# The eighth destination one-hot of each round made by GpSimd

### Which function is being tuned?

```python
src, dst = (edge_index[0], edge_index[1])
agg = jax.ops.segment_sum(x[src], dst, num_segments=N)
h = (1.0 + eps) * x + agg
```

### Which lines change?

Each pair one-hot with j = 7 of a round is made by GpSimd, with the same operation on the same tiles; VectorE makes the other seven. GpSimd does this in the program in which it signals the room: it makes the one-hot of the following round ahead of the room signals of the present one. New semaphores tie the two: `last_hot` tells TensorE that GpSimd's one-hot is there, and VectorE that `keyslot` may be written over; `keys_slotted` tells GpSimd that new keys are in it. The second signal of VectorE in a round comes behind its seventh one-hot. The remaining lines of the diff, left out here, let `tails_set` and `sorted_back` stand in for two semaphores used once.

```diff
@@ -675,10 +675,29 @@
             link.leave(NR)
 
             pool.wait_ge(sem("plan_moved"), 176)
-            with pool.Fori(0, AROUNDS // 4) as i:
-                for n in load_counts(POOL_, room_i[:, bass.ds(i * 8, 8)], 1, NV // 2 + 4):
-                    pool.wait_ge(sem("windows_taken"), n)
-                    pool.sem_inc(sem("has_room"), 1)
+            def last_pair_hot(k, u):
+                q = u * STRIDE + STRIDE - 1
+                pool.wait_ge(sem("pair_summed"), STRIDE * k + STRIDE)
+                pool.sem_inc(sem("taken"), 1)
+                g_.tensor_scalar(pair_hot[q], iota_w, keyslot[:, q:q + 1], None, ALU.is_equal).then_inc(sem("last_hot"), 1)
+
+            def signal_room(i, more):
+                rooms = load_counts(POOL_, room_i[:, bass.ds(i * 8, 8)], 1, NV // 2 + 4)
+                for u in range(4):
+                    if u < 3:
+                        last_pair_hot(4 * i + u + 1, u + 1)
+                    elif more:
+                        pool.wait_ge(sem("keys_slotted"), i + 2)
+                        last_pair_hot(4 * i + 4, 0)
+                    for n in rooms[2 * u:2 * u + 2]:
+                        pool.wait_ge(sem("windows_taken"), n)
+                        pool.sem_inc(sem("has_room"), 1)
+
+            pool.wait_ge(sem("keys_slotted"), 1)
+            last_pair_hot(0, 0)
+            with pool.Fori(0, AROUNDS // 4 - 1) as i:
+                signal_room(i, True)
+            signal_room(AROUNDS // 4 - 1, False)
...
@@ -1181,6 +1200,8 @@
                         if j % 4 == 0:
                             pe.wait_ge(sem("has_room"), 2 * k + j // 4 + 1)
                             pe.wait_ge(sem("pairs_hot"), 2 * k + j // 4 + 2)
+                        if j == STRIDE - 1:
+                            pe.wait_ge(sem("last_hot"), k + 2)
                         mm(psum[:, bass.ds(regs[j], WC)], low_hot8[u][:, :, j], pair_hot[u * STRIDE + j],
                            start=False, stop=True, skip_group_check=True).then_inc(sem("pair_summed"), 1)
...
@@ -1830,20 +1851,23 @@
 
             dve.wait_ge(sem("keys_copied"), 2 * -(-AG // 4))
             dve.sem_inc(sem("pair_summed"), ARING)
+            dve.sem_inc(sem("last_hot"), 1)
             dve.sem_inc(sem("pairs_hot"), 1)
             with dve.Fori(0, AROUNDS // 4) as i:
                 link.enter(i, 1)
                 dve.wait_ge(sem("pairs_hot"), 8 * i + 1)
+                dve.wait_ge(sem("last_hot"), 4 * i + 1)
                 then(v.tensor_copy(keyslot, win_key[:, bass.ds(i * ARING, ARING)]))
+                dve.sem_inc(sem("keys_slotted"), 1)
                 for u in range(4):
                     k = 4 * i + u
                     dve.wait_ge(sem("pair_summed"), STRIDE * k + STRIDE)
                     v.tensor_tensor(low_hot8[u], iota_l8, low_key[:, bass.ds(k * STRIDE, STRIDE)].unsqueeze(1)
                                     .to_broadcast([P, P, STRIDE]), ALU.is_equal)
-                    for j in range(STRIDE):
+                    for j in range(STRIDE - 1):
                         q = u * STRIDE + j
                         last = v.tensor_scalar(pair_hot[q], iota_w, keyslot[:, q:q + 1], None, ALU.is_equal)
-                        if j % 4 == 3:
+                        if j in (3, STRIDE - 2):
                             last.then_inc(sem("pairs_hot"), 1)
             link.leave(AROUNDS // 4)
```

More of the change, by code:

```diff
@@ L393, in _ @@
             SP_ = mybir.EngineType.SP
-            sp.wait_ge(sem("order_tail"), 1)
+            sp.wait_ge(sem("tails_set"), 1)
             sp.dma_start(order_a[0:P - 1, :], dst[0:(P - 1) * NT].rearrange("(p j) -> p j", j=NT)).then_inc(sem("order_loaded"), 16)
@@ L403, in _ @@
                              a.rearrange("(a b) -> a b", a=FULLE)).then_inc(sem("edges_copied"), 16)
-            sp.wait_ge(sem("tails_set"), 3)
+            sp.wait_ge(sem("tails_set"), 4)
             for p, t in ((dst_p, tail_d), (src_p, tail_z), (typ_p, tail_z)):
@@ L432, in _ @@
                 sp.wait_ge(sem("last_loaded"), 16)
-                sp.dma_start(last_i, dst_p[:, P - 1:P].rearrange("t o -> o t")).then_inc(sem("last_sorted"), 16)
+                sp.dma_start(last_i, dst_p[:, P - 1:P].rearrange("t o -> o t")).then_inc(sem("sorted_back"), 16)
             whole = (NT - 1) // P
@@ L1228, in _ @@
             DVE_ = mybir.EngineType.DVE
-            v.memset(order_a[P - 32:P, NT - TAIL:NT], PADNODE).then_inc(sem("order_tail"), 1)
+            v.memset(order_a[P - 32:P, NT - TAIL:NT], PADNODE).then_inc(sem("tails_set"), 1)
             v.memset(tail_d, PADNODE).then_inc(sem("tails_set"), 1)
@@ L1327, in _ @@
                 srt_link.leave(NT)
-                dve.wait_ge(sem("last_sorted"), 16)
+                dve.wait_ge(sem("sorted_back"), 64)
             dve.wait_ge(sem("last_loaded"), 16)
```

### What did one profiled run look like?

The page is one execution under the profiler, slowest core; times in us unless marked ns, Lnnn a source line. Parts: engine busy times, 40 slices in busy tenths (PEclk is TensorE's granted clock), DMA queues, the critical chain, the costliest instruction groups (busy, mean ns, idle before and its releaser), DMA issues.

```text
span 4276.3 us, 86917 instructions
## 1 busy us (share of the span) xinstructions
PE 3276.5 (77%) x21739; PEld 2234.1 (52%) x21740; DVE 2980.8 (70%) x9415; ACT 1256.3 (29%) x1916; POOL 1812.6 (42%) x1814
## 2 busy tenths in 40 slices
PE   3996888888887888888888853885666666599993
PEld 2763656565555656556555543663444344355551
DVE  2356877677777777777777776679999999823334
ACT  1550111111111111111111110227988888600005
POOL 2006677777777777777777753320000000000000
PEclk9997778878888887887888875658999999899996
DMA  4334333333333333333333320002222222444431
GB/s 110 121 131 126 95 109 110 110 111 109 110 109 110 111 110 109 110 110 110 109 110 111 110 60 17 0 0 83 113 113 113 113 113 113 188 191 195 194 158 30
DMA packets 180959, 465.50 MB, mean 109 GB/s; under 512 B 71955, under 2 KB 101885, under 8 KB 178640
## 3 DMA queue, kind: packets, MB, share of 16 engines
q0 software_dynamic: 82336, 223.26, 17.9%
q1 hardware_dynamic: 91690, 236.03, 14.4%
q10 hardware_dynamic: 6720, 4.22, 0.5%
HBM read 335.70 MB, written 130.13 MB: 109 GB/s over the span
## 4 chain that ended last, share of the span: by engine, by line
POOL 35%; PE 26%; DVE 20%; issue 15%; ACT 1%; DVEq 1%; DMA 1%; POOLq 0%; SPq 0%; ACTq 0%
POOL arena L615 34%; PE psum L1199 10%; DVE arena L1845 10%; DVE work L1841 3%; PE psum L1184 3%; PE psum L946 2%; PE psum L1145 1%; PE psum L1008 1%; PE psum L950 1%; PE psum L938 1%; PE psum L1138 1%; PE psum L958 1%; PE psum L1147 1%; DVEq L380 1%; PE psum L1056 1%
## 5 line engine op out<-in xcount | busy, mean ns | idle before, releaser
L615 POOL DMA_INDIRECT arena<-kvtab,work x1664 | 1631.3, 980 | 741.5 <-issue 506.3
L1008 PE MATMUL psum<-Qsplit,work 128*128 x5028 | 684.7, 250 | 223.7 <-DVE work L1576 159.4
L689 ACT ACTIVATE work<-psum 128x784 f16<-128x784 f32 (+4 forms) x972 | 702.5, 738 | 477.5 <-PE psum L997 275.3
L1056 PE MATMUL psum<-work 128*128 128x136 f32 x3360 | 748.6, 360 | 18.7 <-issue 9.2
L1184 PE MATMUL psum<-arena,work 128*128 128x392 f16 x2400 | 510.7, 344 | 279.5 <-DVE arena L1845 193.9
L1008 PEld LDWEIGHTS psum<-Qsplit,work 128*128 128x128 bf16 x5028 | 497.9, 100 | 415.9 <-issue 278.2
L1056 PEld LDWEIGHTS psum<-work 128*128 128x128 f32 x3360 | 576.2, 239 | 127.3 <-DVE acc L1561 84.7
L1845 DVE TENSOR_SCALAR arena<-arena,keyslot 128x392 f16<-128x392 f16 x2400 | 579.9, 313 | 0.0
L1561 DVE TENSOR_TENSOR acc<-psum,acc 128x136 f32 x1680 | 485.9, 289 | 119.7 <-PE psum L1056 88.0
L1576 DVE TENSOR_TENSOR work<-arena,psum 128x512 f32<-128x512 f32 x416 | 274.4, 679 | 420.9 <-DMA arena<-kvtab,work 415.4
L1184 PEld LDWEIGHTS psum<-arena,work 128*128 128x128 f16 x2400 | 319.4, 144 | 470.7 <-issue 452.9
(11 more groups left out here) (332 smaller groups left out, 2724.5 us busy)
## 6 DMA issues: line engine op xcount, KB each, us to landing
adj_d<-work SPq DMA_DIRECT2D x112, 784.0 KB, 3.3
work<-adj_d SPq DMA_DIRECT2D x8, 5488.0 KB, 16.1
arena<-adj_d SPq DMA_DIRECT2D x8, 5488.0 KB, 16.0
arena<-kvtab,work POOLq DMA_INDIRECT x1664
kvtab<-work SPq DMA_DIRECT2D x49, 512.0 KB
list_d<-work SPq DMA_DIRECT2D x420, 4.5 KB
work<-reset_d SPq DMA_DIRECT2D x104, 64.0 KB
work<-rec_d SPq DMA_DIRECT2D x105, 56.0 KB
```

Source lines behind the costliest of these rows:

```text
L615: return pool.indirect_dma_start(to, None, table, bass.IndirectOffsetOnAxis(ap=idx, axis=0))
L689: return act.activation(to, of, ACT.Copy, **kw)
L1008: last = mm(bank[Q_BANK[q]][:, j * P:(j + 1) * P], hotT[:, t * P:(t + 1) * P], Qsplit[:, bass.ds(regs[t] * (3 * P) + part * P, P)], start= ...
L1056: mm(bank[5 + t % RING // 2][:, t % 2 * 256:t % 2 * 256 + SUMW], hot_step((u + 1) % 2, t), rows3[:, t, 0:SUMW], start=True, stop=True).the ...
```

### How fast was the old version?

| | |
|---|---|
| median of 3 runs | 4281.6 us (4272.08 to 4283.43) |
| the profiled execution's own time | 4278.09 us |
| its span in the profile | 4276.3 us |
| mean granted TensorE clock | 0.848 |
| busy: TensorE, VectorE, ScalarE, GpSimd | 77%, 70%, 29%, 42% of the span |
| count matrix: first and last pair one-hot | 2908.6 and 3692.6 us |

### What happened to the run time?

Change in run time: +2.3%.

The kernel with the change took 4379.2 us (median of 4 runs, 4375.95 to 4381.71) against 4282.3 us before: 97 us slower, a ratio of 1.0231 with a 95% interval of 1.0214 to 1.0249. The prediction was 4350 us, between 4225 and 4425.

A forecast was written before the change was run, and what follows sets the result against it. VectorE was taken to bound the count-matrix stage: 300 rounds, each losing about 0.48 us against 0.242 saved, give +72 us, +68 after a few hide in waits, so 4350 us, between 4225 and 4425.

The forecast's parts named there:

- a GpSimd operation of 0.5 to 0.8 us: Count-matrix stage: the time assumed for each one-hot made by GpSimd, one per round, 300 in all.
- a hold of VectorE for most of that operation: Count-matrix stage: each GpSimd one-hot should hold VectorE for most of its 0.5 to 0.8 us.
- the 0.1 us of VectorE's fixed cost: Count-matrix stage: some 0.1 us of VectorE's fixed cost runs on during each hold and is subtracted from the loss.
- VectorE bounds the stage: While the count matrix is built, VectorE sets the pace: no idle time before its pair one-hots, 2,326 in 760 us.
- 73 us come off VectorE: Count-matrix stage: one one-hot of eight leaves VectorE, 0.242 us in each of 300 rounds, 73 us if nothing else happened.
- VectorE would lose about 0.48 us per GpSimd operation: Count-matrix stage: each GpSimd one-hot costs VectorE about 0.48 us against 0.242 saved; over 300 rounds, +72 us.
- a few us would hide in waits for room: Count-matrix stage: a few of the +72 us are hidden in waits for room, leaving +68.
- the way to the other side: 16-bit one-hots do not exclude each other; 73 us come off, hand-over and ScalarE return a few: 4218 us; faster: chance 0.22.

### Why was the prediction right, and which of its steps missed?

The main cause: while GpSimd makes its one-hot, VectorE's pair one-hots are held up, 0.53 us for each one that GpSimd makes (666.6 us for 2,100 one-hots, against 507.4 at their old 0.242 us each, over 300 GpSimd operations). The one-hot taken off VectorE saves 0.242 us. VectorE is the engine that sets the stage's pace, so 300 x 0.29 = 87 us go onto the end, and about 15 us of extra idle time on VectorE with them. Measured: 97 us slower, 4379.2 against 4282.3 us. Of the 15 us of extra idle time none is spent waiting for another engine; they come from the semaphore wait and the signal that the change added to VectorE's program around the copy of the keys. Three runs show the main cause: with 8 columns in place of 392 on GpSimd and every wait kept, the kernel took 4250.4 us, 31 us less than before; with 196 columns 4302.5 us, and half of the excess in VectorE's one-hots (79.6 us, against 159.2 with 392); with VectorE making all eight again and GpSimd's operation merely beside it, 4412.3 us, with 0.40 us lost per GpSimd operation. Where in the chip the two engines meet, no run shows.

The forecast 4350 us lies 29 us below the measured time, and that it came so close is in good part luck: it rests on a GpSimd operation of 0.5 to 0.8 us where the mean was 1.6, and on a hold of VectorE for most of that operation where it was a third. No run shows the sum's 0.5 to 0.8 us, the hold for most of it, or the 0.1 us of VectorE's fixed cost: the one-hot took GpSimd 1257 ns at the least and 1621 in the mean, and VectorE's one-hots grew by 0.53 us, all told, for each.

Point by point:

- That VectorE bounds the stage was right. It shows 0.0 us idle before its pair one-hots before and after, and the stage's extra 102 us are found on it alone (87 us in these instructions, 15 us idle).
- That 73 us come off VectorE was nearly right as a term: with 8 columns on GpSimd the one-hots took 512.5 us, where before they took 579.9, 67 us less.
- That VectorE would lose about 0.48 us per GpSimd operation was close as a number: 0.53 us.
- The way to that number was wrong in two places which cancelled. GpSimd's operation was put at 0.5 to 0.8 us, the author's estimate. It takes 1257 ns at the least and 1621 in the mean. From 761 ns at the least with 196 columns it grows by (1257 - 761) / 196 = 2.5 ns per column, where GpSimd's two-input f32 products (rows 2) grow by (1054 - 827) / 128 = 1.77 ns. The two differ in operation, inputs and type (f16 against f32), and which of the differences costs the time is open.
- And VectorE was not held for most of GpSimd's operation. Line 1761 (rows 3) does show such a hold, for another pair of operations: VectorE's scalar operation there took 615 ns with no GpSimd instruction beside it, and five of its six long instances (3x896 f32; 1937 to 1985 ns) began 0.55 us into a GpSimd product of about 2.0 us and grew by 1.33 us, nearly the rest of that product. The one-hots did not behave so. Had VectorE been held for most of 1.6 us, say 1.2, the loss would have been some 360 us (an estimate). While one GpSimd one-hot of 1.85 us was under way, three of VectorE's one-hots started; the first and the third were longer by 0.34 and 0.25 us, and the one between took its undisturbed 311 ns. In the whole stage 403 undelayed one-hots lie wholly inside a GpSimd operation. The hold came in pieces and went by the width of GpSimd's operation (159.2 us in all with 392 columns, 79.6 with 196).
- GpSimd lost time as well, beside VectorE's low one-hots: in the changed kernel the 300 low one-hots kept to 670 to 694 ns, while GpSimd's one-hot took 1291 ns in the median of the 74 that met no low one-hot, and 1846 ns in the median of the 75 that began up to 0.2 us behind the start of one.
- That a few us would hide in waits for room was wrong: VectorE has no such waits, and 15 us came on top. At the copy of the keys, once in four rounds, VectorE now stands idle 18 us in all ahead of it and 26 us behind it, 44 us in the stage against 29. Each gap has one length, 142 and 250 ns before and 245 and 342 ns after, so it is the price of one more wait and one more signal in VectorE's program, about 0.2 us each time. With both taken out, and GpSimd's operation left beside, the gaps were 142 and 250 ns again. With 8 columns on GpSimd, and ScalarE at work 697 us of 720, VectorE's idle time even grew by 31 us, half of it these fixed gaps and half waits for GpSimd at the copy, so that even with VectorE's one-hots at 0.244 us the change gave 31 us and not the 64 (4218 us) that the prediction named as the way to the other side.
- TensorE's idle time until GpSimd's room signals rose from 66.5 us (in a stretch of 760) to 267.7 us (in one of 850), the most striking wait in the profile, and was not the cause. With the room signals passed on ahead of the one-hot the kernel took 4387.4 us, no less than the 4379 of the change; and with 8 columns TensorE still idled 150.9 us there while the kernel was faster than before. The first of these runs loosened the order only in part; the stronger sign is that VectorE, on which the time is lost, waits for no other engine.
- TensorE's granted clock in the stage was 0.97 to 1.00 of full speed before and 0.88 to 0.91 after. That is not the cause either, for the same reason: TensorE was at work only 59 to 60% of the stage and held up nothing on VectorE.

### What carries over to other kernels?

Work moved off the bounding engine to GpSimd pays only if what it holds up on that engine is less than what it takes off; here 0.242 us left VectorE and 0.53 us came back as stretched instructions. The hand-over had a price of its own on the bounding engine, here about 0.2 us for each pair of a wait and a signal. Before such a move, compare the shortest and the longest of one shape beside GpSimd, as the median hides it (314 ns before, 310 after). A wait that grows on an engine that is not the bound, as TensorE's for the room signal here, should be tested by taking it away before it is called the cause.

### What did the runs show of the hardware that was not expected?

- VectorE's one-hots of 128x392 in f16 take 302 to 335 ns undisturbed, and beside GpSimd's 392-column operation either that or about 555 or 645 ns, nothing between. With 196 columns on GpSimd the longest is 493 ns, with 8 columns 383 ns.
- GpSimd's comparison against a per-partition value, f16 in and out, takes at the least 299 ns for 8 columns, 761 for 196 and 1257 for 392. Its f32 product of two inputs takes 1054 ns for 512 elements.
- GpSimd is held up in turn: its 8-column operation took 299 to 306 ns in the 22 that met no instruction of VectorE's, and 668 ns in the median of all 300. With 196 columns it took 767 ns in the median of the 153 that met no low one-hot, and 1320 ns in the median of the 77 that began up to 0.2 us behind the start of one.
- One more semaphore wait ahead of VectorE's copy and one more signal behind it made the gaps there longer by 103 and 92 ns, the same each time.
- The low one-hots, with two inputs, were not stretched by the change (694 ns at the longest), but 29 of them were in the run with GpSimd's operation beside an unchanged VectorE (748 to 1050 ns, 6.8 us in all). All 29 are among the 48 that began 78 to 414 ns behind the start of a GpSimd operation; in the change only one began there, and it was not stretched. This is a sign and not the whole rule, as the other 19 of the 48 were not stretched either.
